# TensorE's seeds and sums ahead of its side tasks in each step, with root and statistics of the next sequence at earlier steps

### What does this kernel compute?

```python
xn = _layernorm(x, axis=-1)
x = x + mamba(xn, in_proj_w, conv1d_w, conv1d_b, x_proj_w, dt_proj_w, dt_proj_b, A_log, D_param, out_proj_w) \
      + fp6_quantised_linear(xn, weight, bias)

# mamba: u = silu(causal conv of in_proj(xn)), B, C, dt_low = x_proj(u), delta = softplus(dt_proj(dt_low))
dA = jnp.exp(delta[..., None] * A)                                   # 512 channels x 16 states
dBu = delta[..., None] * B_var[:, :, None, :] * ut[..., None]
def step(h, inp):
    da, dbu, c = inp
    h = da * h + dbu
    y = jnp.einsum('bdn,bn->bd', h, c)
    return (h, y)
y = y + ut * D_param
out = jnp.einsum('bld,ed->ble', y * jax.nn.silu(z), out_proj_w)
```

### What does the change do?

TensorE's seed and sum of a step now come ahead of the side tasks of the same step. In the tables, counted in steps from the first step of the sequence that the task belongs to: ScalarE's weighing of the experts' rows goes from -11 to -15, GpSimd's adding of them from -6 to -8, VectorE's statistics from -8 to -11 (their aggregate follows one step later), GpSimd's root from -1 to -5, and GpSimd's scaling of the inputs (four steps, of the sequence before) from 25 to 26.

```diff
-ACT_AT = {"weigh": -11, "normalise": -3, "turned": (0, 0), ...
+ACT_AT = {"weigh": -15, "normalise": -3, "turned": (0, 0), ...
-DVE_AT = {"max": 0, "statistics": -8}
-POOL_AT = {"gather": -16, "add": -6, "root": -1, "down": 7, "up": 10, "input": 25}
+DVE_AT = {"max": 0, "statistics": -11}
+POOL_AT = {"gather": -16, "add": -8, "root": -5, "down": 7, "up": 10, "input": 26}
...
                 for n in range(BATCH * PIECES):
                     b, q = n // PIECES, n % PIECES
+                    if q % PER_CHUNK == 2:
+                        seed(b, q // PER_CHUNK)
+                    if n and n % 2 == 0:
+                        sum_states(n // 2 - 1)
                     for t in range(TT):
...
                                 turn(k, TB[k], quant_turned)
-                    if q % PER_CHUNK == 2:
-                        seed(b, q // PER_CHUNK)
-                    if n and n % 2 == 0:
-                        sum_states(n // 2 - 1)
                 sum_states(BATCH * PIECES // 2 - 1)
```

More of the change, by code:

```diff
@@ L75 @@
 PE_AT = {"turn_x": (-2, -2), "x": (0, 2, 4, 6), "turn_quant": (9, 9), "bc": 12, "dt": (14, 14, 16, 16), "z": (23, 24, 26, 27)}
-ACT_AT = {"weigh": -11, "normalise": -3, "turned": (0, 0), "x": (4, 6, 8, 10), "round": 5, "silu_u": 11, "quant": (12, 12), "rows": 14,
+ACT_AT = {"weigh": -15, "normalise": -3, "turned": (0, 0), "x": (4, 6, 8, 10), "round": 5, "silu_u": 11, "quant": (12, 12), "rows": 14,
           "dt": (16, 16, 18, 18), "softplus": 20, "z": (26, 27, 29, 30), "silu_z": 31}
-DVE_AT = {"max": 0, "statistics": -8}
-POOL_AT = {"gather": -16, "add": -6, "root": -1, "down": 7, "up": 10, "input": 25}
+DVE_AT = {"max": 0, "statistics": -11}
+POOL_AT = {"gather": -16, "add": -8, "root": -5, "down": 7, "up": 10, "input": 26}
 OUT_PROJ, OUT_COPY = (18, 19, 20, 21), (22, 24)
```

### Where does the old version spend its time?

How to read it: one execution, slowest core, us unless ns; L and a number is a source line. 1 busy time by engine, 2 the same in 40 slices (tenths; PEclk the granted TensorE clock), 3 DMA queues, 4 the chain that set the end, 5 groups by cost and what they waited for, 6 DMA issues and landing times. The chain is left out here.

```text
span 2026.9 us, 22043 instructions
## 1 busy us (share of the span) xinstructions
PE 1669.0 (82%) x6616; PEld 747.4 (37%) x6616; DVE 1511.9 (75%) x2254; ACT 998.1 (49%) x1524; POOL 892.4 (44%) x662
## 2 busy tenths in 40 slices
PE   7388999999999999999987678687886869878465
PEld 7252534536253443526233123233332323323032
DVE  6446474564646466454658999999999999999998
ACT  3115435252533435253565756656575665657542
POOL 2710000000000000000349787978788887877863
PEclk9988989899898989999879677898877788887666
DMA  5573451536364351626234232433424233341520
GB/s 192 197 117 106 78 147 43 89 108 104 105 93 131 58 121 66 105 98 107 88 110 168 104 116 95 129 118 119 145 84 157 95 125 109 119 147 54 166 94 11
DMA packets 103331, 223.83 MB, mean 110 GB/s; under 512 B 12913, under 2 KB 65266, under 8 KB 99554
## 3 DMA queue, kind: packets, MB, share of 16 engines
q1 hardware_dynamic: 100194, 214.70, 38.2%
q0 software_dynamic: 3072, 8.37, 1.3%
HBM read 169.57 MB, written 53.48 MB: 110 GB/s over the span
## 5 line engine op out<-in xcount | busy, mean ns | idle before, releaser
L1325 POOL TENSOR_TENSOR work<-rep,bc 128x1024 f32<-128x1024 f32 x256 | 596.4, 2355 | 152.8 <-PE ps L1657 144.3
L1554 DVE TENSOR_TENSOR_SCAN ps<-ps,work 128x512 f32<-128x512 f32 x512 | 624.0, 1219 | 14.1 <-POOL work L1325 8.3
L1447 ACT ACTIVATE ps<-rep,a_neg 128x512 f32<-128x512 f32 x512 | 344.9, 688 | 294.2 <-DVE work L1560 292.2
L832 DVE TENSOR_REDUCE m<-ps 128x1 f32<-128x512 f32 x512 | 328.1, 685 | 164.0 <-PE ps L967 160.4
L719 ACT ACTIVATE prob<-ps 128x1024 f32<-128x1024 f32 x256 | 257.5, 1021 | 233.2 <-PE ps L991 231.4
L1560 DVE TENSOR_TENSOR work<-ps,bc 128x512 f32<-128x512 f32 x512 | 344.2, 672 | 0.0
L637 POOL TENSOR_TENSOR m_parts<-m,nil 128x16 bf16<-128x16 f32 x32 | 7.0, 220 | 590.0 <-DVE m L832 590.0
L1632 PE MATMUL ps<-xn_sb,front_w 128*128 128x512 f32 (+1 forms) x448 | 214.4, 632 | 33.3 <-ACT xn_sb L1381 33.3
L1657 PE MATMUL ps<-work,pick 128*32 128x512 f32 x1024 | 163.5, 717 | 83.5 <-DVE work L1560 83.5
L967 PE MATMUL ps<-k_st,q_st 96*128 96x512 bf16 x512 | 202.3, 439 | 35.6 <-DVE m L832 25.4
L991 PE MATMUL ps<-q_st,k_st 99*128 99x512 bf16 x512 | 166.5, 423 | 0.9 <-DVE e_rest L808 0.4
(11 more groups left out here) (206 smaller groups left out, 2004.2 us busy)
## 6 DMA issues: line engine op xcount, KB each, us to landing
rep<-rep_rows SPq DMA_DIRECT2D x128, 512.0 KB, 6.3
front_w<-in_w SPq DMA_DIRECT2D x32, 1024.0 KB, 8.5
bc<-bc_rows SPq DMA_DIRECT2D x32, 512.0 KB, 4.7
rep_rows<-inputs SPq DMA_DIRECT2D x32, 512.0 KB, 5.4
qk_parts<-parts SPq DMA_DIRECT2D x96, 128.0 KB
q_st<-qk_parts SPq DMA_DIRECT2D x96, 128.0 KB, 10.1
k_st<-qk_parts SPq DMA_DIRECT2D x96, 128.0 KB, 11.5
dispatch<-zeros SPq DMA_DIRECT2D x4, 1280.0 KB, 10.6
```

Source lines behind the costliest of these rows:

```text
L832: nc.vector.tensor_reduce(m[:, g % 2, qt, 2 * pair + i:2 * pair + i + 1], ps[:, S0 + i, :], AX.X, ALU.max).then_inc(s_reduced, 1)
L1325: nc.gpsimd.tensor_tensor(work[:, n % WS, :, :], rep[:, g % RS, 2 * h:2 * h + 2, 1, :], bc[:, k, 0, :].unsqueeze(1).broadcast_to([P, 2, SE ...
L1447: nc.scalar.activation(state(m), rep[:, g % RS, 2 * h + i, 0, :], ACT.Exp, scale=a_neg[:, c, 2 * h + i, k:k + 1]).then_inc(decay_ready, 1)
L1554: nc.vector.tensor_tensor_scan(state(m), state(m), work[:, n % WS, i, :], 0.0, ALU.mult, ALU.add).then_inc(state_ready, 1)
```

### How fast was the old version?

| | us |
|---|---|
| time, median of 3 runs (2023.09 to 2027.42) | 2026.22 |
| the profiled execution, its own time | 2028.68 |
| its span | 2026.9 |
| stretch 1240 to 1370 of the span, about one sequence of the second layer | 130.00 |
| VectorE (DVE) busy in it | 126.64 |
| GpSimd (POOL) busy in it | 106.62 |
| TensorE (PE) matmuls busy in it | 103.35 |
| ScalarE (ACT) busy in it | 81.40 |
| TensorE's mean granted clock in it, as a share of full speed | 0.83 |

### Faster or slower?

About level: a run takes 0.18% less time than it did.

The changed kernel takes 2023.3 us (median of 20 runs, 2017.02 to 2026.07) against 2026.47 us before (20 runs): ratio 0.9982, 95% interval 0.9975 to 0.9988. It is faster by 0.18%, some 3 us; 2012 us had been forecast. The profiled execution spans 2022.9 us, 4.0 us less than before.

What follows compares the result with a forecast made beforehand. VectorE was taken to bound the second layer, so only its idle time could return: 2026.2 - 11 (statistics) - 5 (scan waits) + 2 (new idle time) = 2012 us, 8 times in 10 between 2005 and 2022.

Steps and rivals of the forecast that it cites:

- The wait ahead of the statistics: VectorE's five waits of about 2.2 us for GpSimd's add, forecast to go with the add ending near 1267: 11 us saved.
- The scans' old waits for ScalarE: VectorE's 5.8 us ahead of scans waiting for ScalarE's decays; an earlier root was to remove most: 5 us saved.
- the 16 forecast: VectorE's idle time to be saved: 11 us ahead of the statistics and 5 us ahead of scans.
- The step that failed: TensorE's side tasks at even steps: waits of about 1 us at ScalarE, absorbed by its lead; 2 us new idle allowed.
- the way to a slower kernel: ScalarE's weighing at -15 meets unfetched rows; VectorE loses about 3 us net in seven sequences, 2033 us; slower by over 0.2%: 0.07.
- GpSimd's drive of step 24: With TensorE's sum first, this drive starts near 1262 instead of 1266.05 and the add ends near 1267, ahead of the statistics.

### Why was the prediction wrong?

**What was right.** VectorE bounds the second layer, and only its idle time could be won. The wait ahead of the statistics (11 us in five sequences) went to zero: the moved tasks alone, with the add ahead of the inputs' scaling and of the drive of step 26, took 7.2 us of it, and the new order on top of them the other 3.8. The scans' old waits for ScalarE (5.8 us) went too, since the root came 15 us earlier in a sequence. Those were 17 us of idle time in the changed kernel, for the 16 forecast. With the moved tasks alone, TensorE's order left as it was, the kernel took 2017.8 us against 2027.3 (ratio 0.9954), 9.5 us less: 3.8 us of the wait ahead of the statistics stayed, and 5.2 us went into a VectorE instruction that GpSimd held up.

**The step that failed.** The prediction said that the side tasks, now behind sums whose reads they did not need, would be late by about 1 us where ScalarE takes their results, and that its lead would absorb this; it allowed 2 us of new idle time in all. The changed kernel has 13.2 us: 7.95 us ahead of `gate_y` in step 10, 4.4 us ahead of the first scan of step 21 and 0.85 us at one place in the seventh sequence. That is the main cause of the measured outcome: seed and sum ahead of the side tasks brought 13 us of new waits against the 17 us of old ones that were gone, which leaves 4 us in the profile and 3 in the measured time (2023.3 us for 2026.5). Against the moved tasks alone the new order made the kernel some 5.7 us slower (ratio 0.9982 for 0.9954). The new order alone, without the moved tasks, made the kernel slower, 2046.2 us for 2027.3 (ratio 1.009).

**Its first half, ahead of gate_y (7.95 us).** The prediction looked for the harm at ScalarE, and not at `gate_y`, VectorE's gating of a finished block, which needs TensorE's last sum of that block. TensorE has no lead in the first eight steps of a sequence: 16 convolution matmuls and a sum take 8.04 us, two steps of VectorE 6.9 us, and before the change the last sum was ready 0.1 us ahead of its use. With the sum first TensorE idled 4.15 us for reads, though the tokens lay ready 1.4 us earlier than before, and began the convolution 3.2 us later against VectorE's own progress, with one sum of 1.06 us less left to do behind it. It started at half clock, as it had before the change too, but now nothing hid that loss, and it finished late, by up to 2.2 us. With the old order put back in those eight steps alone the waits ahead of `gate_y` fell from 10.0 to 2.1 us (that is the last one of the kernel, which was there before) and the time to 2016.0 us.

**Its second half, in step 21 (4.4 us).** ScalarE's lead was not enough there. The dt projection of step 16 came 6.2 us later, ScalarE waited 1.9 us for it and then ran without a pause into a softplus with two table loads, which writes no decay for 4.5 us, and the next decay came 0.63 us late in all seven sequences. With the old order in steps 14 and 16 alone these seven waits were gone, and the kernel took 2016.9 us. (In its profile only 3.7 us of the gain over the changed kernel come from the first scan on; the rest lies ahead of it.) The weighing of 1.7 us in step 17, which the prediction named as the way to a slower kernel, is not the cause: it stayed in that step and the waits went, and they appeared with the weighing at its old step. (The prediction's 2033 us for that way does not come out either: 3 us more lost than won in each of seven sequences would be 2026 + 21 = 2047 us.)

**A step that was right for another reason in part.** The prediction expected the early sum to bring GpSimd's drive of step 24 from 1266 to about 1262 us; it came at 1264.8 us. VectorE was 1.1 us later there, and the seed and sum that the drive waits for took 2.07 and 1.94 us at a granted clock of 0.50, where they had taken 1.02 and 1.06 us. With the new order and the old task steps the statistics waited as long as before, 10.7 us: without the add's new place the order wins nothing there. With the new place and the old order 3.8 us of the wait stayed, so the order's own gain there is about 4 us, for 13 us of new waits.

**What stays open.** Why the new order alone costs 19 us in the median, while the waits in its profile add up to 14.4, was not followed further. Nor was the new wait of 0.85 us in the seventh sequence. The old order was not put back in the convolution's and the dt steps together, so what the new order would be worth in the other steps alone is not measured. The time ahead of the first scan differed by up to 4.6 us between the profiled executions, for a reason not looked for, so differences of a few us between two kernels are better read from the first scan on.

### What carries over to other kernels?

In an engine that runs in program order, ask first which task has its inputs, and not only which matters most: here a sum that waited for reads ahead of side tasks that were ready used up their slack, and the work behind it started 3.2 us later and still at half clock. Ask of each engine, stage by stage, whether it has a lead or is paced: the same reordering cost 8 us in the eight steps where TensorE's work per two steps (8.0 us) exceeded that of the bounding engine (6.9 us), 4.4 us in two more, and little in the others. A change of two parts should be costed part by part; here one alone was worth 9.5 us, and the other took more than half of it back.

### What did the runs show of the hardware?

A small VectorE instruction can be held by GpSimd. The TENSOR_SCALAR of 128x32 (L1535) took 0.18 us at best and 1.18 us in five of seven sequences of the kernel with the moved tasks alone. That kernel, GpSimd:

```profile
1311.86 2.35 POOL L1325 TENSOR_TENSOR work<-rep,bc 128x1024 f32<-128x1024 f32 x1
```

and VectorE:

```profile
1313.08 1.18 DVE L1535 TENSOR_SCALAR front_absmax<-front_absmax 128x32 f32<-128x32 f32 x1
```

GpSimd's multiplication ends at 1314.21 and VectorE's instruction at 1314.26; in the other four sequences it also ended 0.04 to 0.06 us behind GpSimd's. Where GpSimd stood idle it took 0.18 us (at 1198.79 in the kernel before). The Trainium skill, SBUF — State Buffer, Terms, describes a port pair of VectorE and GpSimd that one holds for a whole instruction while the other is blocked; the trace agrees in this row. Over seven sequences this group was busy 8.2 us in that kernel and 3.0 us before, 5 us that its ratio carries. The first line is of that kernel, the second of the kernel before:

```profile
L1535 DVE TENSOR_SCALAR front_absmax<-front_absmax 128x32 f32<-128x32 f32 x7 | 8.2, 1171 | 0.7
...
L1535 DVE TENSOR_SCALAR front_absmax<-front_absmax 128x32 f32<-128x32 f32 x7 | 3.0, 429 | 0.7
```

GpSimd was at work when VectorE came to it in six of seven sequences of that kernel, and in one of seven before.
